# The first attention's transfers in another order: the second batch's spill behind the first row maxima

## The chip, the cores and the metric

The kernel runs on the 8 cores of one Trainium2 chip, and every core runs the same program on its own copy of the inputs. The time is that of the slowest core in microseconds, from one launch. TensorE (PE) multiplies matrices, VectorE (DVE) and ScalarE (ACT) work on elements, GpSimd (POOL) helps, and SyncE (SP) issues the transfers, which 16 DMA engines carry out.

## The reference

Four blocks follow each other; each normalises `x`, runs one attention and one feed-forward part, and adds their gated product. Only the first attention is touched: 16 heads of width 8, 2 batches of 1024 tokens, causal, each query seeing itself and 64 tokens back.

```python
xn = _layernorm(x, axis=-1)
qkv = (x @ w_qkv).reshape(B, S, 3, N_HEADS, D_K)      # x is xn here
q = _apply_rope(q)
k = _apply_rope(k)
allowed = (j <= i) & (j >= i - WINDOW)
scores = jnp.einsum('bhqd,bhkd->bhqk', q, k) * D_K ** (-0.5) + bias
attn = jax.nn.softmax(scores, axis=-1)
out = jnp.einsum('bhqk,bhkd->bhqd', attn, v)
return out @ w_o
```

## The kernel before

`projections` and `split` make the queries and keys of all 16 heads, 512 tokens at a time, and cut each float32 value into three bfloat16 parts (high, middle, low). The parts lie in SBUF in `parts`, carved by `prep_buffers`. A head's rows must then stand in other partitions than those in which they were made, and each part is needed more than once, so they go through DRAM:

- `spill(b, g0, g1)` writes head groups g0 to g1 of batch b to the DRAM tensor `parts`, with 3 transfers for the queries and 3 for the keys (L567). The sum of one call's sizes is what it moves.
- `fill(s)` reads one step's rows back into slot `s % 3` of `B.Q` and `B.K`, with 4 transfers (L584). A step is four heads of one batch; steps 0 to 3 are batch 0, steps 4 to 7 batch 1.
- `max_rows(i)` sends item i's row maxima, split in two parts `B.hi` and `B.lo`, into two rows of the queries' slot (L596), again 4 transfers.

In this attention an item is a step, and there are eight. For each item TensorE first computes the scores whose maxima VectorE takes (`ring_use`, L826 with the masks L834 and L837), nine uses to an item, the ninth a transpose of the maxima (L818). ScalarE copies them out (`high`, L1382), VectorE takes the remainder (`low`, L1781), and SyncE sends the rows. Then TensorE computes the logits with the maxima already subtracted (`logits`, L859 with masks L864), ScalarE takes exponentials (L1410) into `B.PT`, TensorE multiplies them with the values (`weigh`, L890), and ScalarE takes the sums into `B.o` (`take`, L1392). Among the 16 logits of an item stand the ring uses of the item after it and the first use of the item after that; `a.sent` says behind which logit each stands. Only the first of these waits for a `fill` (`kq`, one semaphore per slot).

All of SyncE's transfers go to one queue in the order of the code. The order of SyncE in `attention` is `spill(0, 0, 1)`, `fill(0)`, six transfers of ones (L629), `spill(0, 1, 4)`, `spill(1, 0, 4)`, `fill(1)`, `fill(2)`, and then per item `max_rows` and later fills.

`parts` ends up over `B.PT` and `B.o`: `prep_at` is where `PT` begins, three scratch areas of 1024 words lie in front of `parts`, `PT` has 4096 words, and so the first 1024 words of `parts` lie in `PT`. That is why ScalarE waits for all 12 spills of both batches (the counts `parts` and `other_parts`) ahead of its first exponential:

```python
b.PT = c.f32(8 * BL).rearrange("p (s n) -> p s n", s=8)
b.o = c.f32(a.halves * 4 * a.batches * a.queries).rearrange("p (h g t) -> p h g t", h=a.halves, g=4)
```

```python
if s == 1:
    sp.wait_ge(*e["parts"](16 * 6 * 2))
```

The second snippet stands in `fill`: it holds SyncE at `fill(1)` until both spills of batch 0 have landed. The other two attentions that use these functions have `batches == 1`.

Of the kernel before, what the change touches and what calls it, by code (L numbers as in the profile page):

```python
# [16 lines left out]
BL = 512  # L17
# [206 lines left out]
def build(nc, w, out):  # L224
    with ExitStack() as ctx:
# [106 lines left out]
        c = Carver()  # L332
# [3 lines left out]
        c = Carver(c.at)  # L336
# [6 lines left out]
        def prep_buffers(a, at):  # L343
            c = Carver(at)
            held = a.batches * SEQ
            return (c.f32(2 * BL).rearrange("p (x t) -> p x t", x=2), c.f32(2 * BL).rearrange("p (x t) -> p x t", x=2),
                    c.f32(2 * BL).rearrange("p (x t) -> p x t", x=2),
                    c.bf16(3 * 2 * held).rearrange("p (x r t) -> p x r t", x=2, r=3))
        PB0 = prep_buffers(A0, prep_at)

        for l in range(DEPTH):
            c = Carver()
# [9 lines left out]
        c = Carver(BF.work_at)  # L362
# [6 lines left out]
        c = Carver(a1_weights)  # L369
# [5 lines left out]
        c = Carver(3 * TOK)  # L375
# [11 lines left out]
        c = Carver(ARENA - F1_WEIGHTS)  # L387
# [3 lines left out]
        c = Carver()  # L391
# [14 lines left out]
        c = Carver()  # L406
# [139 lines left out]
        def _(sp):  # L546
# [6 lines left out]
            def attention(a, e, B, meanwhile=()):  # L553
# [6 lines left out]
                def spill(b, g0, g1):  # L560
                    rows = slice(g0 * a.heads * a.width, g1 * a.heads * a.width)
                    for x, runs in enumerate((Q_SPILL, K_SPILL)):
                        sp.wait_ge(*pr["lo"](1 + max(i for i, (y, n) in enumerate(a.pieces) if y == x and n // SB == b)))
                        t = slice(b * SEQ, b * SEQ + (a.queries, SEQ)[x])
                        for i, n, p, step in runs:
                            part = parts[rows, x, p:p + n, t] if step else parts[rows, x, p:p + 1, t].broadcast_to((rows.stop - rows.start, n, t.stop - t.start))
                            sp.dma_start(copies[x][rows, i:i + n, t], part).then_inc(e[("parts", "other_parts")[b]].sem, 16)  # L567


                def fill(s):  # L570
                    b, g4 = divmod(s, 4)
                    if s >= a.slots:
                        sp.wait_ge(*e["summed"]((s - a.slots + 1) * a.packs * len(a.items) // a.steps))
                    if s == 1:
                        sp.wait_ge(*e["parts"](16 * 6 * 2))
                    if s == 4:
                        sp.wait_ge(*e["other_parts"](16 * 6))
                    for r in range(a.tiles):
                        h = g4 * a.heads + a.head(r, 0)
                        heads = slice(h, h + a.chunks) if a.halves == 2 else slice(h, h + a.heads - r, a.tiles)  # L580
                        at = slice(a.span * r, a.span * r + a.rows)
                        for x, into in enumerate((B.Q, B.K[:, :, :, r])):
                            t = slice(b * SEQ, b * SEQ + (a.queries, SEQ)[x])
                            sp.dma_start(into[at, s % a.slots], spread[x][heads, :, t].rearrange("c r t -> r c t")) \  # L584
                              .then_inc(e["kq"][s % a.slots].sem, 16)
# [42 lines left out]
                        row = a.max_row(r)  # L628
                        sp.dma_start(B.K[row:row + 2, s, :, r], w["one_rows"][:, 0:a.chunks]).then_inc(e["ones"].sem, 16)  # L629
                spill(0, 1, 4)  # L630
                for b in range(1, a.batches):
                    spill(b, 0, 4)
                for s in range(1, a.slots):
                    fill(s)
                for i in range(len(a.items)):
                    max_rows(i)
                    done = a.after_rows.get(i - 1)
                    if done is not None:
                        write_back(done)
                    if i in a.after_rows:  # L640
                        gather(a.after_rows[i])
                    s, qbs = a.items[i]
                    if qbs[0] == 0 and s >= 1 and s + a.slots - 1 < a.steps:
                        fill(s + a.slots - 1)
                    if i == 2:
                        for group in meanwhile:
                            fetch(group)
                    if done is not None:
                        spread_out(done)
# [636 lines left out]
        def _(act):  # L1286
# [72 lines left out]
            def tiled(a, e, B, after_values=None, after_maxima=None, first_lists=None, softened=None):  # L1359
# [25 lines left out]
                def take(i, q):  # L1385
                    s, qbs = a.items[i]
                    b, g = divmod(s, 4)
                    half, qb, segs, first, last = a.quads[qbs][q]
                    f = i * a.fills + sum(x[4] for x in a.quads[qbs][:q])
                    act.wait_ge(*e["summed"](i * a.packs + q + 1))  # L1390
                    t = slice(b * a.queries + qb * a.block, b * a.queries + (qb + 1) * a.block)
                    act.activation(B.o[:, half, g, t], bank[a.sum_banks[f % len(a.sum_banks)]][:, 0:a.block], ACT.Copy).then_inc(e["taken"].sem, 1)  # L1392

                high(0)
                if after_maxima:
                    after_maxima()
                act.wait_ge(*e["parts"](16 * 6 * 2))
                if a.batches > 1:
                    act.wait_ge(*e["other_parts"](16 * 6))
                for i in range(len(a.items)):  # L1400
                    quads = a.quads[a.items[i][1]]
                    for q in range(a.packs):
# [1073 lines left out]
```

## Time and profile before

| | |
|---|---|
| median of 3 runs | 1360.02 us (1349.67 to 1367.24) |
| profiled execution | 1349.59 us |
| its span on the slowest core (core 2) | 1347.9 us |
| spans of the 8 cores | 1334.9 to 1347.9 us |
| busy: PE, DVE, ACT, POOL | 75%, 58%, 44%, 18% of the span |

Every row below is of the profiled execution, whose time stands 1.7 us above its span and 10.4 us under the median of the three runs. Busy shares are means over some thirty stages. The first attention takes about 180 us of the span, from 56 to 235 us.

### The profile page before, as it was taken

How to read it: one execution, taken by the hardware profiler on the slowest of the kernel's cores; microseconds unless marked ns; L12 is line 12 of the kernel's file. 1: busy time of each engine (PE TensorE's matmuls, PEld its weight loads, DVE VectorE, ACT ScalarE, POOL GpSimd, SP SyncE). 2: the span in 40 equal slices, each digit the busy share in tenths (PEclk: the TensorE clock that was granted, in tenths of full speed). 3: DMA queues.
4: the chain of work that ended last, by engine and by line, in shares of the span. 5: the costliest groups of instructions: out<-in, count | busy, mean ns of one | idle time of the engine just before them, and what ended most of it. 6: DMA issues, size and time to landing. Idle time of an engine off the chain costs nothing.

```text
span 1347.9 us, 22273 instructions; the slowest of 8 cores (1334.9 to 1347.9 us)
## 1 busy us (share of the span) xinstructions
PE 1011.7 (75%) x8578; PEld 551.5 (41%) x8590; DVE 776.9 (58%) x1540; ACT 597.4 (44%) x1448; POOL 240.5 (18%) x251
## 2 busy tenths in 40 slices
PE   5658995948858995895987587998497436597986
PEld 2336662335345333633633253222145334382333
DVE  2834530955945476485444655774947991556741
ACT  3325561545645455554533502676331002333675
POOL 4000111710900063072003001223200004000001
PEclk9779997979979988896777676998796557695998
DMA  3636320340340035024040160101000003120000
GB/s 97 175 86 173 86 63 32 73 112 1 87 121 2 1 77 120 13 68 116 2 152 0 22 143 1 25 2 34 17 1 2 1 2 140 30 77 1 16 11 20
DMA packets 45149, 74.28 MB, mean 55 GB/s; under 512 B 13291, under 2 KB 17556, under 8 KB 44276
## 3 DMA queue, kind: packets, MB, share of 16 engines
q1 hardware_dynamic: 45044, 72.86, 20.6%
q8 instruction: 68, 1.11, 0.4%
q14 instruction: 37, 0.30, 0.1%
HBM read 36.05 MB, written 11.72 MB: 35 GB/s over the span
## 4 chain that ended last, share of the span: by engine, by line
PE 47%; DVE 21%; SPq 10%; DMA 8%; ACT 7%; issue 6%; POOL 1%; ACTq 0%; PEld 0%; DVEq 0%; PEldq 0%
SPq L675 6%; PE psum L890 5%; PE psum L859 5%; DVE arena L1905 4%; PE psum L826 4%; DMA arena<-dens 3%; DVE m_part L1761 3%; DVE arena L1887 2%; PE psum L1027 2%; DMA arena<-arena 2%; PE psum L771 2%; PE psum L756 2%; PE psum L1043 2%; PE psum L1051 2%; PE psum L1045 2%
## 5 line engine op out<-in xcount | busy, mean ns | idle before, releaser
L1410 ACT ACTIVATE arena<-psum 128x512 f32<-128x512 f32 (+4 forms) x416 | 205.9, 548 | 132.7 <-PE psum L859 63.4
L1761 DVE TENSOR_REDUCE m_part<-psum 128x2 f32<-128x1024 f32 (+1 forms) x128 | 146.9, 1185 | 46.8 <-PE psum L826 33.6
L859 PE MATMUL psum<-arena 128*128 128x192 bf16 (+4 forms) x724 | 134.7, 284 | 26.1 <-DMA arena<-arena 13.8
L2333 POOL TENSOR_TENSOR arena<-arena 128x512 f32<-128x512 f32 x64 | 107.7, 1696 | 260.6 <-DVE arena L1905 260.1
L890 PE MATMUL psum<-arena 128*32 128x256 f32 (+3 forms) x1472 | 104.0, 395 | 25.1 <-POOL arena L2318 21.5
L1348 ACT ACTIVATE arena<-psum,arena 128x128 f32<-128x128 f32 x256 | 90.9, 426 | 26.0 <-DVE arena L1716 26.0
L859 PEld LDWEIGHTS psum<-arena 128*128 128x128 bf16 x736 | 56.6, 100 | 109.9 <-ACT arena L1410 53.6
L826 PE MATMUL psum<-arena 48*128 48x192 bf16 (+5 forms) x576 | 81.6, 327 | 24.6 <-DVE arena L1781 6.6
L1905 DVE SCALAR_TENSOR_TENSOR arena<-psum,arena 128x512 f32<-128x512 f32 x128 | 87.0, 744 | 17.1 <-ACT arena L1492 14.2
L739 PE MATMUL psum<-arena 64*64 64x128 f32 x1024 | 48.1, 342 | 55.9 <-DMA arena<-arena 40.1
L1755 DVE TENSOR_REDUCE m_all<-psum 128x4 f32<-128x768 f32 (+1 forms) x64 | 58.2, 918 | 51.1 <-PE psum L837 51.0
L704 POOL TENSOR_TENSOR arena<-arena 128x1024 f32<-128x1024 f32 (+1 forms) x13 | 20.7, 1601 | 370.5 <-DMA arena<-dens 370.5
L1713 DVE TENSOR_REDUCE arena<-psum 128x8 f32<-128x1024 f32 x32 | 39.2, 1224 | 68.6 <-PE psum L743 68.3
L1014 PE MATMUL psum<-hT,arena 128*128 128x512 f32 x128 | 62.7, 613 | 6.6 <-DVE hT L1853 5.0
L2318 POOL TENSOR_SCALAR_AFFINE_SELECT arena<-arena 128x128 f32<-128x128 f32 x128 | 37.3, 314 | 167.1 <-ACT arena L1410 167.1
L1348 ACT ACTIVATION_READ_ACCUMULATOR arena<-psum,arena 128x1 f32 x256 | 66.4, 267 | 0.0
L739 PEld LDWEIGHTS psum<-arena 64*64 64x64 f32 x1024 | 38.2, 172 | 68.0 <-issue 38.1
L1173 PE MATMUL psum<-arena 128*128 128x16 bf16 x1536 | 41.1, 171 | 29.1 <-issue 28.3
L890 PEld LDWEIGHTS psum<-arena 128*32 128x32 f32 x1472 | 37.4, 110 | 57.4 <-issue 33.0
L1492 ACT ACTIVATE arena<-psum 128x1024 f32<-128x1024 f32 x32 | 32.8, 1023 | 54.1 <-PE psum L1014 54.1
L1173 PEld LDWEIGHTS psum<-arena 128*128 128x128 bf16 x1536 | 40.6, 100 | 32.7 <-issue 32.5
L1887 DVE SCALAR_TENSOR_TENSOR arena<-arena 128x1024 f32<-128x1024 f32 x32 | 49.2, 1539 | 4.7 <-POOL arena L2333 3.5
(268 smaller groups left out, 1866.7 us busy)
## 6 DMA issues: line engine op xcount, KB each, us to landing
arena<-arena SPq DMA_DIRECT2D x256, 64.0 KB, 2.0
arena<-parts SPq DMA_DIRECT2D x48, 192.0 KB
arena<-arena SPq DMA_DIRECT2D x60, 128.0 KB, 2.4
arena<-dens SPq DMA_DIRECT2D x10, 512.0 KB
arena<-in_f_w SPq DMA_DIRECT2D x2, 2048.0 KB
parts<-arena SPq DMA_DIRECT2D x5, 576.0 KB, 4.6
arena<-in_f_tab SPq DMA_DIRECT2D x1, 2048.0 KB
parts<-arena SPq DMA_DIRECT2D x10, 192.0 KB, 4.1
```

The costliest lines, as they stand in the source:

```text
L675: sp.dma_start((BF.Q, BF.K)[x][row:row + 32, 2 * four + h // 2, blk(n)], staged[32 * h:32 * h + 32, i % 4, half, :]) \
L739: pe.matmul(dst[HALF * h:HALF * h + HALF, r * BL + g * P:r * BL + (g + 1) * P].rearrange("p (k x) -> p k x", k=2), BF.Q[rows, g, u * P + H ...
L826: mm = pe.matmul(dst[:, at:at + x1 - x0], B.Q[a.key_rows(h, False), slot, c, qt * P:(qt + 1) * P], keys_of(h, False, slot, c, slice(x0, x1 ...
L859: mm = pe.matmul(dst[:, at:at + q1 - q0], keys_of(r, True, slot, c, slice(kt * P, (kt + 1) * P)), B.Q[a.key_rows(r, True), slot, c, base + ...
L890: mm = pe.matmul(dst[r, q0:q1], B.V[:, b, g, kt, r], p, start=first and k == 0, stop=last and k == len(segs) - 1, skip_group_check=True)
L1173: mm = pe.matmul(bank[2 * v + q][:, at_s * 2 * KEY_LOW:(at_s + 1) * 2 * KEY_LOW], onea[:, v, t, :, e], onew[:, x, v, t, :, e], start=(x == ...
L1348: act.activation(BF.P[:, u % 4, r, g, :], score_ring[u % 2][:, r * BL + g * P:r * BL + (g + 1) * P], ACT.Exp, bias=BF.low[:, u, r, g:g + 1 ...
L1410: act.activation(B.PT[:, n % 8, 0:cols], bank[a.logit_banks[n % len(a.logit_banks)]][:, 0:cols], ACT.Exp, scale=a.scale) \
L1761: dve.tensor_reduce(row[:, h0:h1 + 1:h1 - h0], score_ring[r % 2].rearrange("p (r x) -> p r x", r=2)[:, :, 0:x1 - x0], AX_X, ALU.max).then_ ...
L1887: dve.scalar_tensor_tensor(out=staged[:, i % 4], in0=inverse[:, i % 2].unsqueeze(1).broadcast_to((P, 2, BL)), scalar=1e12, in1=by_cos[:, i ...
L1905: dve.scalar_tensor_tensor(out=into, in0=bank[2 * (i % 2) + half], scalar=V[:, 2 * x + half:2 * x + half + 1], in1=table, op0=ALU.mult, op ...
L2333: pool.tensor_tensor(by_cos[:, i % 2, half], by_cos[:, i % 2, half], by_sin[:, i % 2, half], op).then_inc(e["sum"].sem, 1)
```

## The change

In the first attention, SyncE sends `fill(1)` and the first item's maxima rows ahead of the second batch's spill, and `fill(2)` behind that spill. The third scratch area of `prep_buffers` is twice as large there, so that `parts` begins where `PT` ends. ScalarE's wait for all spills moves from ahead of the first exponential to ahead of the first copy into `B.o`. For the other two attentions (one batch) the order and the waits are as before.

```diff
-                    c.f32(2 * BL).rearrange("p (x t) -> p x t", x=2),
+                    c.f32(2 * BL + (2 * BL if a.batches > 1 else 0))[:, 0:2 * BL].rearrange("p (x t) -> p x t", x=2),
...
                 spill(0, 1, 4)
-                for b in range(1, a.batches):
-                    spill(b, 0, 4)
-                for s in range(1, a.slots):
-                    fill(s)
+                fill(1)
+                if a.batches == 1:
+                    fill(2)
                 for i in range(len(a.items)):
                     max_rows(i)
+                    if i == 0 and a.batches > 1:
+                        spill(1, 0, 4)
+                        fill(2)
...
                     act.wait_ge(*e["summed"](i * a.packs + q + 1))
+                    if a.batches > 1 and f == 0:
+                        act.wait_ge(*e["parts"](16 * 6 * 2))
+                        act.wait_ge(*e["other_parts"](16 * 6))
...
-                act.wait_ge(*e["parts"](16 * 6 * 2))
-                if a.batches > 1:
-                    act.wait_ge(*e["other_parts"](16 * 6))
+                if a.batches == 1:
+                    act.wait_ge(*e["parts"](16 * 6 * 2))
```

SyncE's queue at the place where the order changes, the difference of the two. L567 is a spill's transfer (96 partitions are groups 1 to 3 of batch 0, 128 the whole of batch 1), L584 a fill's, L596 one of the maxima rows.

```order
 L567 DMA parts<-arena 96x3x1024
 L567 DMA parts<-arena 96x1024
+L584 DMA arena<-parts 48x2x1024 x4
+L596 DMA arena<-arena 2x8x128 x4
 L567 DMA parts<-arena 128x3x1024
 L567 DMA parts<-arena 128x2x1024
```

The second fill and the first rows now stand ahead of the six transfers of 128 partitions. A second piece of the same difference shows the end of that spill.

```order
 L567 DMA parts<-arena 128x3x1024
 L567 DMA parts<-arena 128x1024
-L584 DMA arena<-parts 48x2x1024 x8
-L596 DMA arena<-arena 2x8x128 x8
+L584 DMA arena<-parts 48x2x1024 x4
+L596 DMA arena<-arena 2x8x128 x4
 L584 DMA arena<-parts 48x2x1024 x4
 L596 DMA arena<-arena 2x8x128 x4
```

One fill of four transfers and the second item's rows are left behind it. On TensorE nothing moves. Its order, in both kernels, where the third step's keys are first read, among the first item's logits (kernel before, with the waits):

```order
L859 MATMUL psum<-arena 128x64 [waits att_probs]
L859 MATMUL psum<-arena 128x192 x2
L864 MATMUL psum<-w_masks,w_identb 128x64
L864 MATMUL psum<-w_masks,w_identb 128x192 x2
L826 MATMUL psum<-arena 128x128 [waits att_kq2,att_maxed]
L826 MATMUL psum<-arena 128x128 x3
```

`att_kq2` is the semaphore of slot 2, which `fill(2)` raises; this product stands in the same row of TensorE's order as before, while the fill that it waits for has moved in SyncE's. ScalarE in the changed kernel, in its first item (L1414 is the exponential, L1397 the copy into `B.o`):

```order
L1414 ACTIVATE arena<-psum 128x192 [waits att_logits] x4
L1414 ACTIVATE arena<-psum 128x448 [waits att_summed,att_logits] x4
L1397 ACTIVATE arena<-psum 128x512 [waits fprep_moved0,att_parts,att_summed]
L1414 ACTIVATE arena<-psum 128x320 [waits att_summed,att_logits]
L1384 ACTIVATE arena<-psum 32x128 [waits att_scored]
```

The waits on `att_parts` and on `fprep_moved0` (the name under which `other_parts` is counted) stand at the first copy, behind twelve exponentials.

## Rows read from the trace of the kernel before

**Rows 1.** All cores: span, mean granted clock of TensorE.

```profile
core 0: 1347.7 us, clock 0.838
...
core 2: 1347.9 us, clock 0.837
```

**Rows 2.** The page: shares of the chain that ended last.

```profile
PE 47%; DVE 21%; SPq 10%; DMA 8%; ACT 7%; issue 6%; POOL 1%; ACTq 0%; PEld 0%; DVEq 0%; PEldq 0%
```

**Rows 3.** The chain in order of time, core 2: start us, us, what.

```profile
74.28 0.50 SPq L596
74.82 6.12 DMA arena<-arena
81.03 0.58 PE psum L859 x3
...
129.51 3.83 DMA arena<-arena
```

**Rows 4.** SyncE's queue in order of time: start, length, line, transfer, count.

```profile
47.65 1.82 SPq L584 DMA_DIRECT2D arena<-parts  x4
...
53.69 13.91 SPq L567 DMA_DIRECT2D parts<-arena  x12
67.65 5.41 SPq L584 DMA_DIRECT2D arena<-parts  x8
73.10 26.62 SPq L596 DMA_DIRECT2D arena<-arena  x8
```

**Rows 5.** All engines around the start of the first item, core 2; idle in brackets.

```profile
69.40 0.28 DVE L1781 SCALAR_TENSOR_TENSOR arena<-psum,arena 32x128 bf16<-32x128 f32 x1 [0.75 <-ACT arena L1382]
...
81.03 0.58 PE L859 MATMUL psum<-arena 128*128 128x192 bf16 x3 [11.96 <-DMA arena<-arena]
```

**Rows 6.** Windows of one microsecond: TensorE busy, its clock, DMA share, GB/s.

```profile
54.00:55.00 1.00, 1.00 (x5) 0.50 0.41 127
55.00:56.00 1.00, 1.00 (x6) 0.50 1.00 285
...
64.00:65.00 1.00, 0.78 (x8) 1.00 1.04 395
...
69.00:70.00 1.00, 0.07 (x1) 0.94 1.04 371
70.00:71.00 1.00, 0.00 (x0) 0.50 0.92 201
...
79.00:80.00 1.00, 0.00 (x0) 0.50 0.60 99
```

**Rows 7.** Transfers issued 40 to 100 us: count, KB each, median us to landing.

```profile
arena<-parts SPq DMA_DIRECT2D x12, 192.0 KB
parts<-arena SPq DMA_DIRECT2D x2, 768.0 KB, 6.4
```

**Rows 8.** The page: transfers of the whole program, the small SBUF copies.

```profile
arena<-arena SPq DMA_DIRECT2D x256, 64.0 KB, 2.0
```

**Rows 9.** TensorE in order of time: the only 128-column key product there.

```profile
93.21 0.29 PE L826 MATMUL psum<-arena 48*128 48x128 bf16 x4
```

**Rows 10.** ScalarE in order of time, 60 to 120 us.

```profile
82.16 0.60 ACT L1410 ACTIVATE arena<-psum 128x512 f32<-128x512 f32 x1 [12.79 <-PE psum L864]
...
96.14 0.59 ACT L1392 ACTIVATE arena<-psum 128x512 f32<-128x512 f32 x1
```

**Rows 11.** Windows around a later stop of TensorE, same columns.

```profile
131.00:132.00 1.00, 0.57 (x16) 1.00 0.51 164
...
135.00:136.00 1.00, 1.00 (x9) 0.50 0.88 205
...
137.00:138.00 1.00, 1.00 (x8) 0.50 0.51 82
...
139.00:140.00 1.00, 1.00 (x15) 1.00 0.25 90
```

**Rows 12.** TensorE on core 0, its first product of logits.

```profile
82.17 0.58 PE L859 MATMUL psum<-arena 128*128 128x192 bf16 x3 [12.41 <-DMA arena<-arena]
```


## The prediction

> **What bounds the kernel now.** I read the cores first, since the slowest one is the time: cores 2 and 0 end within 0.2 us of each other [rows 1], so a gain has to be there on both. The shares of the chain that ended last come next. TensorE has 47% of it, SyncE's issuing 10% and the transfers 8% [rows 2]; the program has some thirty stages, and the change touches the opening of one. So I read that opening in the chain in order of time [rows 3]: SyncE issues until 74.82, a transfer of maxima rows takes 6.12 us to land, and TensorE starts the first logits at 81.03. What that start waits for is seen best on the engine that makes the rows: VectorE has them ready at 69.68 (69.40 + 0.28), and TensorE has stood idle for 11.96 us [rows 5]. SyncE only comes to them at 73.10, since 12 spills (13.91 us) and 8 fills (5.41 us) stand ahead of them in its queue [rows 4]. And they land late because the engines are full with what is ahead: in windows of 1 us the DMA share is about 1 from 55 us on and falls to 0.60 at 79 to 80, so the backlog ends at 79.6, and the rows are in 1.3 us later [rows 3, 6]. The opening is bound by transfers, about 11.3 us from rows made to rows used.
>
> **What is in that backlog.** A fill is four transfers of 192 KB, 0.79 MB. The largest spill of 128 partitions is 768 KB for three parts [rows 7]; by the shapes in SyncE's order the six of batch 1 are then 3.15 MB, and those of groups 1 to 3 of batch 0, with 96 partitions, 2.36 MB. Together with two fills that is 7.08 MB between 54.75 (the share of the window 54 to 55 is 0.41, that of the next 1.00, [rows 6]) and 79.6. The rate falls from 371 to 201 GB/s at 70.0 [rows 6]. I take that for the border of spills and fills: 5.51 MB of spills in 15.25 us (361 GB/s), and 1.57 MB of fills in 9.6 us, 4.8 us each.
>
> **The change part by part.**
>
> *SyncE's order.* The smaller spill is unchanged: 2.36 MB from 54.75 at the early rate of about 300 GB/s (285 at 55 us, [rows 6]) lasts to 62.6, and 1.3 us more for the landing gives 63.9. Here the wait in `fill(1)` now bites, with nothing behind it but the rows, which are not ready before 69.68. Its four issues take 1.82 us on a queue that isn't full [rows 4], its data flow from 65.2 to 70.0. `max_rows(0)` is then issued as VectorE ends, at 69.7; the fourth transfer begins 1.7 us after the first (73.10 to 74.82, [rows 3, 4]), at 71.4. How long it takes to land without a backlog the trace doesn't show for this line; small SBUF copies take 2.0 us [rows 8], the backlogged one took 6.12 [rows 3]. I take 2.1, as the queue ahead is empty, and the first logits start at 73.6 instead of 81.03: **7.4 us earlier**. The other end is 77.5, 3.5 us earlier.
>
> The Trainium skill, "DMA: Bandwidth & Descriptors", section "Queues, rings and completion order", says that a semaphore write lands after every earlier write of its DMA engine; by that the rows wait for `fill(1)` and not for the spill issued behind them, which speaks for 73.6. No row here shows small rows ahead of a spill.
>
> *The spill that moved* (six issues, 7.9 us of the 13.91 at the full queue's pace) now runs beside the first item. Issued from 71.9, flowing from 73.0 (1.1 us after the first issue, as 53.69 to 54.75), it lasts 8.7 us at 361 GB/s, to 81.7, and has landed at 83.0.
>
> *`fill(2)`* is behind it: 4.8 us more of flow, to 86.5, and 1.3 for the landing, 87.8. Who waits for it? TensorE's first product with slot 2, which in the trace is at 93.21 to 93.27, the one with 128 columns [rows 9], 12.2 us after the start at 81.03. From a start at 73.6 it is due at **85.8**. So TensorE stands for **2.0 us** in the middle of item 0, and everything behind that product in its queue stands too (the logits, the value products and so ScalarE). In the kernel before `fill(2)` was in before the item began, hence no row of this wait. Bounds: at 389 to 395 GB/s for the spill the stall is 1.3 us, at 300 it is 3.8; zero if `fill(2)` flows at twice its rate.
>
> *The clock.* TensorE's clock was at 0.50 when the item began and would be again, in both orders, so that part cancels. A stop inside the item is new. The nearest row is a stop ahead of the fourth item, where TensorE did nothing from 131.6 until another set of maxima rows had landed at 133.3, 1.7 to 1.8 us (busy 0.57 of 131 to 132; 129.51 + 3.83, [rows 3, 11]): the granted clock then was 0.50 (1.2 GHz instead of 2.4) at 135 to 138 and 1.00 at 139, some 3.3 us at half speed with TensorE busy throughout, **1.7 us lost**. I charge it in full, as the stop has the same length; its other end is nothing.
>
> *ScalarE's wait.* Moved to the first copy, which stands 15.1 us after the start (96.14, [rows 10]), thus at 88.7 or later; the second spill has landed at 83.0. Cover of 5.7 us: no cost. Were it gone, TensorE's next block would wait for the bank that this copy empties. Ahead of the first exponential (82.16) the old wait cost nothing either, as ScalarE waited 12.79 us for the logits, but it would in the new order: 83.0 against about 74.7. The removed overlap with `PT` is what lets the item start at all.
>
> *The second item's rows* are made 16.6 us after the start, at 90.2; SyncE has issued `fill(2)` by 83.3. No cost. The weights fetched in item 2 keep their place relative to the item.
>
> **The sum**: 7.4 − 2.0 − 1.7 = 3.7 us earlier from item 0 on. Behind that the items follow each other by engines' waits, each shifted by the same amount, and the stage ends in a barrier; I find no transfer that stays fixed in time. Core 0, with its first logits at 82.17 and the same 12 us of standing [rows 12], gains about as much. So the profiled execution of 1349.6 (span 1347.9 and 1.7 around it) would become 1345.9. It stands 10.4 us under the median of the three runs. The three and the profiled one lie at 1349.6, 1349.7, 1360.0 and 1367.2: the median 1360.0 and the middle of the four, 1354.8, are both fair; I take the mean, 1357.4, less 3.7: **1353.7 us**. The move is 0.3%; 2% (27 us) is about what a measurement can tell from no change.
>
> **The rivals.**
>
> 1. *`fill(2)` comes in time* (no stall, clock stays up): 7.4 us earlier, 1350.0. For it: the spill alone flows at 390 GB/s in the second half of the backlog, and a 2.0 us shorter path is enough. Against it: 201 GB/s and less as soon as fills flow [rows 6]. The Trainium skill, "DMA: Bandwidth & Descriptors", section "Anatomy of one DMA", fits a transfer issued from GpSimd at about 2.0 us plus its bytes at 436 GB/s, an estimate of 3.8 us for `fill(2)` instead of 6.1 us, released at 85.5, which is this rival's case. The trace's fills don't run at that rate.
>
> 2. *The rows are caught by the spill behind them* and land after 6 us as before: start at 77.4, product due at 89.6, `fill(2)` in at 87.8, no stall. 3.6 us earlier, 1353.8. For it: the 6.12 us row. Against it: that row's backlog was ahead, not behind.
>
> 3. *Slower: `fill(2)` takes over.* Spill and fill, 3.94 MB, would have to reach TensorE after 91.5 (85.8 + 7.4 − 1.7), which needs the pair to flow at 228 GB/s or less, against 290 as the sum has it. If reads from DRAM stall behind the writes and the whole runs at the fills' 164 to 201 GB/s, take 200: 19.7 us from 73.0, released at 94.0, 8.2 us of stall and the clock's 1.7. That is 2.5 us slower than before, 1359.9. Against it: the spills' 361 GB/s were reached with a fill's traffic behind them in the same queue.
>
> 4. *It doesn't do what it says*: SyncE's block at `fill(1)` lasts beyond 69.7, since spill and fill land late, and pushes the rows. It has 5.8 us of room (63.9 to 69.7), so that is a small case; I leave it in the 3.5 us end of the first step.
>
> **How the numbers follow.** Forecast (stall of 1.3 to 3.8 us, gain 1.9 to 6.1) 0.60; rival 1 0.13; rival 2 0.13; rival 3 0.10; the rest, one core or another stage moving the other way, 0.04. The range takes the fastest execution less the largest gain, 1349.6 − 7.4 = 1342.2, and the slowest less the forecast's, 1367.2 − 3.7 = 1363.5; rival 3's 1359.9 is inside. Every case is within 2%: faster 0.02, same 0.96, slower 0.02, where the ends are left to the scatter of the runs, 1.3% between the lowest and the highest.
>
> **What would show it.** The first logits at 73 to 75 on core 2; SyncE's four rows of L596 at 69.7; then an idle time of about 2 us on TensorE ahead of the 128-column key product, put down to a transfer from `parts`; a granted clock of 0.50 for some 3 us behind it; the first copy into `o` waiting for its sums and not for a transfer; item 1 beginning 3 to 4 us earlier than before. Wrong would be: a first start later than 77.5 (the rows' landing), a stall over 4 us (the rates), a copy that waits for the spill, or an item 1 earlier with an end of the span that isn't (a fixed time behind it that I haven't seen).

## The result, and the profile after

| | before | after |
|---|---|---|
| median of 23 runs | 1349.67 us | 1344.2 us |
| profiled execution | 1349.59 us | 1342.13 us |
| span of its slowest core | 1347.9 us (core 2) | 1340.4 us (core 6) |

The ratio is 0.9957, with a 95% interval of 0.9938 to 0.9977: 3.1 to 8.4 us faster, 5.8 in the middle. (Executions in which the cores of one die ran at a lower clock are left out of every ratio here; medians hold them.) The 23 runs of before have a median 10.4 us below that of the three shown ahead of the prediction.

The cores, which answer to [rows 1], span and mean clock:

```profile
core 0: 1338.0 us, clock 0.854
...
core 2: 1321.2 us, clock 0.857
...
core 6: 1340.4 us, clock 0.851
```

The slowest is now core 6; core 2, the slowest of before, is 27 us shorter. So single cores can't be compared by their spans from one execution to the next; what the change did is read inside the stage. The chain's shares, which answer to [rows 2]:

```profile
PE 45%; DVE 21%; SPq 12%; DMA 8%; ACT 7%; issue 6%; POOL 1%; PEld 0%; PEldq 0%; ACTq 0%; DVEq 0%
```

TensorE lost two points of the chain and SyncE's issuing gained two. I would not read more into it, as the chain runs through another core. The opening shows the change itself. SyncE's queue on core 6, answering to [rows 4] (start, length, line, transfer, count):

```profile
54.60 6.33 SPq L567 DMA_DIRECT2D parts<-arena  x6
64.60 1.72 SPq L584 DMA_DIRECT2D arena<-parts  x4
69.90 2.21 SPq L596 DMA_DIRECT2D arena<-arena  x4
72.16 5.87 SPq L567 DMA_DIRECT2D parts<-arena  x6
78.07 3.46 SPq L584 DMA_DIRECT2D arena<-parts  x4
```

The smaller spill takes 6.33 us to issue, SyncE waits for its landing until 64.60, sends `fill(1)`, waits for VectorE until 69.90, sends the rows, and only then the second batch's spill and `fill(2)`. The spill of batch 1 is issued in 5.87 us, not at the full queue's pace. VectorE's `low` on the same core, then TensorE, answering to [rows 5, 9] (L861 is the first product of logits, L828 the product with the third step's keys; brackets are the idle time before it and what ended it):

```profile
69.59 0.28 DVE L1785 SCALAR_TENSOR_TENSOR arena<-psum,arena 32x128 bf16<-32x128 f32 x1 [0.75 <-ACT arena L1384]
...
94.53 0.28 DVE L1785 SCALAR_TENSOR_TENSOR arena<-psum,arena 32x128 bf16<-32x128 f32 x1 [4.21 <-ACT arena L1384]
```

```profile
73.30 0.58 PE L861 MATMUL psum<-arena 128*128 128x192 bf16 x3 [4.04 <-DMA arena<-arena]
...
88.97 0.29 PE L828 MATMUL psum<-arena 48*128 48x128 bf16 x4 [3.24 <-DMA arena<-parts]
```

The rows are ready at 69.87 and used at 73.30, 3.4 us later, where core 2 had taken 11.35 before. Then TensorE stands 3.24 us for keys that come from `parts`: a wait that the trace of before doesn't have. In windows of 1 us on core 6 (TensorE busy, clock, DMA share, GB/s), answering to [rows 6, 11]:

```profile
73.00:74.00 1.00, 0.70 (x6) 0.50 0.93 344
...
79.00:80.00 1.00, 1.00 (x12) 0.70 1.15 309
...
81.00:82.00 1.00, 0.98 (x14) 1.00 0.91 86
...
86.00:87.00 1.00, 0.00 (x0) 1.00 0.71 211
87.00:88.00 1.00, 0.00 (x0) 1.00 0.30 104
...
90.00:91.00 1.00, 1.00 (x11) 0.50 0.00 0
...
93.00:94.00 1.00, 1.00 (x14) 0.87 0.00 0
```

The engines start on the spill at 73 and move 301 to 373 GB/s until 80; from 81 to 88, with the end of the spill and the fill together, they move 86 to 285 GB/s. TensorE's clock is 0.50 (1.2 GHz) when the item starts, comes back to 1.00 (2.4 GHz) near 79.6, stays at 1.00 through the stop, falls to 0.50 at 90 with TensorE at work again, and is back at 0.87 in 93. On core 2 the stop was 2.15 us and the clock didn't fall:

```profile
84.00:85.00 1.00, 0.00 (x0) 1.00 0.18 31
...
88.00:89.00 1.00, 1.00 (x16) 1.00 0.00 0
```

ScalarE's first copy into `o` (L1397), which carries the moved wait, stands directly behind an exponential (no idle in brackets), answering to [rows 10]:

```profile
93.08 0.59 ACT L1397 ACTIVATE arena<-psum 128x512 f32<-128x512 f32 x1
```

When the spill it waits for had landed is told by the spill's own six transfers (first and last issue, then the time from issue to landing: least, median, most):

```profile
L567 SPq DMA_DIRECT2D parts<-arena x6: 406/1112/1269, 72.2 to 76.8; - x6
...
DMA to landing us min/median/max: 4.4/7.5/10.1
```

The last, issued at 76.8, has landed by 86.9, 6.2 us ahead of the copy and 2.1 us ahead of the keys.

What the stage gained is best seen from one row per item on every core, the start of VectorE's `low` (L1781 before, L1785 after, 8 per attention). A "step" is the time from one to the next; "end" is from the last one to ScalarE's first output of the projection, and the last column from the first `low` to the next stage's first write of `hT`. Means of the eight cores of the profiled execution, in us; the names of the experiments are those of the next section:

| kernel | step 1 | 2 | 3 | 4 | 5 | 6 | 7 | end | first low to next stage |
|---|---|---|---|---|---|---|---|---|---|
| before | 29.7 | 15.0 | 16.0 | 20.3 | 15.1 | 15.4 | 12.6 | 20.5 | 171.3 |
| after | 24.9 | 15.0 | 16.2 | 20.0 | 15.0 | 15.3 | 12.6 | 20.5 | 165.0 |
| again | 24.5 | 15.0 | 16.1 | 20.1 | 15.1 | 15.3 | 12.6 | 20.5 | 165.7 |
| place_only | 30.3 | 15.0 | 15.9 | 20.6 | 15.0 | 15.5 | 12.6 | 20.5 | 171.4 |
| order_only | 30.2 | 15.0 | 16.2 | 22.7 | 15.2 | 15.3 | 12.6 | 20.5 | 173.5 |
| fill2_first | 21.1 | 15.6 | 15.9 | 22.6 | 15.2 | 15.4 | 12.6 | 20.5 | 164.6 |
| parts_away | 20.1 | 15.1 | 16.1 | 21.8 | 15.1 | 15.3 | 12.6 | 20.5 | 163.1 |
| weights_apart | 23.7 | 20.9 | 23.1 | 15.1 | 15.1 | 15.2 | 12.6 | 20.5 | 171.8 |
| f2_weights_apart | 20.3 | 21.4 | 23.7 | 15.3 | 15.1 | 15.2 | 12.6 | 20.5 | 169.3 |
| all_three | 19.7 | 21.4 | 23.3 | 15.1 | 15.0 | 15.3 | 12.6 | 20.5 | 168.3 |
| tables_late | 24.8 | 15.0 | 16.3 | 15.2 | 15.1 | 15.2 | 12.6 | 28.7 | 166.6 |
| best | 19.8 | 15.0 | 16.0 | 15.2 | 15.0 | 15.3 | 12.6 | 28.4 | 161.8 |
| weights_ahead_of_keys | 39.7 | 15.6 | 15.6 | 15.8 | 15.6 | 15.7 | 12.7 | 20.5 | 176.5 |
| tables_halved | 20.0 | 15.0 | 16.1 | 17.0 | 18.2 | 15.6 | 12.6 | 20.5 | 161.4 |

The first step lost 4.8 us and the whole stretch 6.3, against 5.8 measured for the whole program. The rest of the 6.3 lies mostly behind the column "end" (1.4 us); `again` doesn't repeat it (0.3 us), so only the first step is the change's for certain. Of the other steps one stands out: the fourth, 17.1 to 24.3 us before and 16.5 to 23.5 after, core by core. It waits for the fourth item's rows, which the next stage's weights hold up. After, on core 6:

```profile
135.70 0.60 PE L861 MATMUL psum<-arena 128*128 128x192 bf16 x3 [6.11 <-DMA arena<-arena]
```

This wait is as long in both kernels, but differs by up to 7 us between cores; it is why core 6, with its 3 us gained in the first step (27.9 to 24.9) and 3.4 lost in the fourth (20.1 to 23.5), took no less time for the stretch than before.

### The profile page after: what moved, and what is told of

It is laid out like the page before. It is cut to its first block, busy times and chain, and to the rows that moved or that the text cites. A ratio compares the mean times of both kernels' runs of the same rounds, so it can differ in the third digit from the quotient of the medians.

```text
span 1340.4 us, 22285 instructions; the slowest of 8 cores (1321.2 to 1340.4 us)
## 1 busy us (share of the span) xinstructions
PE 1004.0 (75%) x8590; PEld 547.1 (41%) x8590; DVE 778.9 (58%) x1540; ACT 597.1 (45%) x1448; POOL 240.9 (18%) x251
## 4 chain that ended last, share of the span: by engine, by line
PE 45%; DVE 21%; SPq 12%; DMA 8%; ACT 7%; issue 6%; POOL 1%; PEld 0%; PEldq 0%; ACTq 0%; DVEq 0%
SPq L677 7%; PE psum L892 6%; PE psum L861 5%; PE psum L828 3%; DVE arena L1909 3%; DVE m_part L1765 3%; DMA arena<-dens 3%; DMA arena<-parts 2%; PE psum L1029 2%; PE psum L773 2%; PE psum L758 2%; DMA arena<-arena 2%; DVE arena L1891 2%; PE psum L1045 2%; PE psum L1053 2%
## 5 line engine op out<-in xcount | busy, mean ns | idle before, releaser
L1414 ACT ACTIVATE arena<-psum 128x512 f32<-128x512 f32 (+4 forms) x416 | 206.1, 548 | 137.2 <-PE psum L861 71.1
L861 PE MATMUL psum<-arena 128*128 128x256 bf16 (+3 forms) x736 | 139.1, 288 | 25.5 <-DMA arena<-arena 14.3
L861 PEld LDWEIGHTS psum<-arena 128*128 128x128 bf16 x736 | 57.0, 100 | 106.6 <-ACT arena L1414 54.0
L828 PE MATMUL psum<-arena 48*128 48x192 bf16 (+5 forms) x576 | 81.3, 326 | 24.6 <-DMA arena<-parts 9.9
L1909 DVE SCALAR_TENSOR_TENSOR arena<-psum,arena 128x512 f32<-128x512 f32 x128 | 87.0, 744 | 17.3 <-ACT arena L1496 14.4
L1350 ACT ACTIVATION_READ_ACCUMULATOR arena<-psum,arena 128x1 f32 x256 | 69.6, 283 | 0.0
L1175 PE MATMUL psum<-arena 128*128 128x16 bf16 x1536 | 40.8, 171 | 28.7 <-issue 27.9
```

The costliest lines, as they stand in the source:

```text
L828: mm = pe.matmul(dst[:, at:at + x1 - x0], B.Q[a.key_rows(h, False), slot, c, qt * P:(qt + 1) * P], keys_of(h, False, slot, c, slice(x0, x1 ...
L861: mm = pe.matmul(dst[:, at:at + q1 - q0], keys_of(r, True, slot, c, slice(kt * P, (kt + 1) * P)), B.Q[a.key_rows(r, True), slot, c, base + ...
L1175: mm = pe.matmul(bank[2 * v + q][:, at_s * 2 * KEY_LOW:(at_s + 1) * 2 * KEY_LOW], onea[:, v, t, :, e], onew[:, x, v, t, :, e], start=(x == ...
L1350: act.activation(BF.P[:, u % 4, r, g, :], score_ring[u % 2][:, r * BL + g * P:r * BL + (g + 1) * P], ACT.Exp, bias=BF.low[:, u, r, g:g + 1 ...
L1414: act.activation(B.PT[:, n % 8, 0:cols], bank[a.logit_banks[n % len(a.logit_banks)]][:, 0:cols], ACT.Exp, scale=a.scale) \
L1909: dve.scalar_tensor_tensor(out=into, in0=bank[2 * (i % 2) + half], scalar=V[:, 2 * x + half:2 * x + half + 1], in1=table, op0=ALU.mult, op ...
```

## The experiments

Each ratio is against runs of the kernel before on the same chip in the same hours.

### again: the changed kernel once more

No edit. 

> The changed kernel once more, beside the others of this group. Theory (rows land 9 us earlier, TensorE then stands 2 to 5 us for the third step's keys): ratio to the kernel before about 0.996, as measured. In its profile the first logits start at 71 to 75 us on each core, and TensorE stands for 2.2 to 4.8 us ahead of the 128-column key product. Rival (the gain lies elsewhere and the opening is not its source): the first step from the first item's low to the second item's low is not shorter than the 27.8 to 31.2 us of before.

Measured: 0.9967, interval 0.9937 to 0.9996. First step 22.2 to 26.4 us on the eight cores, none as long as before's shortest, 27.8, and a stop of 2.0 to 5.4 us ahead of the third step's keys. The result repeats, and the opening is its place.

### place_only

```diff
                 spill(0, 1, 4)
-                fill(1)
-                if a.batches == 1:
-                    fill(2)
+                for b in range(1, a.batches):
+                    spill(b, 0, 4)
+                fill(1)
+                fill(2)
...
-                    if i == 0 and a.batches > 1:
-                        spill(1, 0, 4)
-                        fill(2)
```

> Only the place of the parts and ScalarE's late wait are changed; SyncE's order is that of before. Theory: the first logits wait for the maxima rows behind 12 spills and 8 fills, at 81 to 87 us as before, so nothing is gained: ratio 0.999 to 1.001. Rival (ScalarE's wait for all spills ahead of its first exponential was the cause): faster by 3 to 6 us, ratio 0.996.

Measured: 1.0008 (0.9982 to 1.0035). TensorE on core 4:

```profile
81.75 0.58 PE L859 MATMUL psum<-arena 128*128 128x192 bf16 x3 [13.91 <-DMA arena<-arena]
```

The start at 81.75, 13.91 us idle for the rows, is that of before (81.0 to 86.7 us on its eight cores). ScalarE's wait was no cause by itself.

### order_only

```diff
-                    c.f32(2 * BL + (2 * BL if a.batches > 1 else 0))[:, 0:2 * BL].rearrange("p (x t) -> p x t", x=2),
+                    c.f32(2 * BL).rearrange("p (x t) -> p x t", x=2),
...
-                    if a.batches > 1 and f == 0:
-                        act.wait_ge(*e["parts"](16 * 6 * 2))
-                        act.wait_ge(*e["other_parts"](16 * 6))
...
-                if a.batches == 1:
-                    act.wait_ge(*e["parts"](16 * 6 * 2))
+                act.wait_ge(*e["parts"](16 * 6 * 2))
+                if a.batches > 1:
+                    act.wait_ge(*e["other_parts"](16 * 6))
```

> Only SyncE's order is changed; the parts lie over the probabilities as before, and ScalarE waits for all spills ahead of its first exponential. Theory: TensorE starts its first logits at 73, but after three of them stands until ScalarE may begin, when the second batch's spill has landed at 83 to 84, against 82 to 88 before; fill(2) lands in that time, so no stop later: gain of 0 to 3 us, ratio 0.998 to 1.000, worse than the whole change by 2 to 4 us. Rival (the place matters for nothing and the order is all): ratio 0.996 as the whole change, first exponential at 74.

Measured: 0.9999 (0.9977 to 1.0020). TensorE, then SyncE's spill of batch 1, then ScalarE (L1412 is its exponential), on core 2:

```profile
71.95 0.59 PE L861 MATMUL psum<-arena 128*128 128x192 bf16 x3 [4.03 <-DMA arena<-arena]
```

```profile
70.82 5.88 SPq L567 DMA_DIRECT2D parts<-arena  x6
```

```profile
85.08 2.32 ACT L1412 ACTIVATE arena<-psum 128x512 f32<-128x512 f32 x4 [16.86 <-DMA parts<-arena]
```

TensorE starts at 71.95, as in the whole change, but ScalarE may begin only at 85.08, after 16.86 us put down to a transfer into `parts`. So the spill took 14.3 us from its first issue to its landing. ScalarE's start is at 84.8 to 86.8 us on the eight cores, 1 to 3 us later than I had expected, and the first step is as long as before. Each half alone gives nothing that these intervals can show; the gain is in having both. The two halves are one edit: the order makes the rows early, the place lets ScalarE use them.

### fill2_first

```diff
                     if i == 0 and a.batches > 1:
-                        spill(1, 0, 4)
                         fill(2)
+                        spill(1, 0, 4)
```

> The third step's keys (fill(2)) are sent ahead of the second batch's spill, behind the maxima rows. Theory: fill(2) is issued from 72 to 74 us and lands near 79, before TensorE asks for it at 85.5 to 87, so the stop of 2.2 to 4.8 us is gone, and with it the half-speed stretch behind it: the first step takes 20.5 to 22 us instead of 22.3 to 26.0, the time falls by another 3 to 5 us, ratio to before 0.992 to 0.994. The spill then lands near 87, and the first copy into o, at 88 to 89, is the next thing late: if it waits, it costs 0 to 2 us. Rival (the stop is paid back later, since the fourth item waits for rows behind the weights whatever the time of the opening): the first step is shorter, but the time is that of the changed kernel, 0.996.

Measured: 0.9939 (0.9914 to 0.9964). TensorE on core 0, first logits and the product with the third step's keys:

```profile
73.49 0.59 PE L861 MATMUL psum<-arena 128*128 128x192 bf16 x3 [4.03 <-DMA arena<-arena]
...
85.80 0.29 PE L828 MATMUL psum<-arena 48*128 48x128 bf16 x4
```

The second has no idle time: the stop is gone, on all cores, and the first step is 20.1 to 21.8 us. What was next in line shows on ScalarE, whose first copy now waits for the spill, as the expectation had it:

```profile
90.37 0.60 ACT L1397 ACTIVATE arena<-psum 128x512 f32<-128x512 f32 x1 [1.54 <-DMA parts<-arena]
```

On three cores the second step took 16.4 to 16.5 us instead of 15.0, with the clock at 0.50 for part of it on core 0. The mean gain in step 1 over the changed kernel's two profiles is 3.9 and 3.4 us; a fourth step that was 2.6 us longer in this execution took most of it, so the stretch only fell by 0.4 to 1.1 us in the profile. The ratio isn't told apart from the changed kernel's, and so leaves the rival (the stop is paid back in the fourth item) standing. The stage speaks against it: `order_only` has as long a fourth step (22.7) without an early opening, and from `tables_late` to `best` (below), where the fourth step is 15.2 in both, the first step falls by 5.0 us and the stretch by 4.8.

### parts_away

On top of `fill2_first`: the parts over three buffers that only the first norm used.

```diff
-                    c.f32(2 * BL + (2 * BL if a.batches > 1 else 0))[:, 0:2 * BL].rearrange("p (x t) -> p x t", x=2),
-                    c.bf16(3 * 2 * held).rearrange("p (x r t) -> p x r t", x=2, r=3))
+                    c.f32(2 * BL).rearrange("p (x t) -> p x t", x=2),
+                    (Carver() if a.batches > 1 else c).bf16(3 * 2 * held).rearrange("p (x r t) -> p x r t", x=2, r=3))
...
-                    if a.batches > 1 and f == 0:
-                        act.wait_ge(*e["parts"](16 * 6 * 2))
-                        act.wait_ge(*e["other_parts"](16 * 6))
```

> The third step's keys ahead of the spill, and the parts laid over three buffers that are free by then instead of over the sums' buffer, so that ScalarE waits for no spill at all. Theory: in the kernel with the keys ahead of the spill ScalarE's first copy waited about 1.7 us for the second batch's spill on the cores where it landed late, and on those the next step took 16.4 instead of 15.0 us at half clock; both go, 1 to 3 us on half of the cores: first step 20 to 21 us everywhere, second 15.0; ratio 0.991 to 0.994, which may not be told from 0.9939. Rival (the wait is covered): the same steps as with the keys ahead alone.

Measured: 0.9924 (0.9886 to 0.9961). The first step is 20.0 to 20.2 us on every core and the second 15.0 to 15.2; ScalarE's first copy (L1394 here), on core 0, waits for nothing:

```profile
90.98 0.59 ACT L1394 ACTIVATE arena<-psum 128x512 f32<-128x512 f32 x1
```

### weights_apart, f2_weights_apart, all_three

The first is the changed kernel with the weights' groups moved, the others are `fill2_first` and `parts_away` with the same edit (and, in the last, a wait for the spill ahead of the weights, which overwrite the parts).

```diff
                     max_rows(i)
+                    if i in (1, 2):
+                        for group in (meanwhile[:2], meanwhile[2:])[i - 1]:
+                            fetch(group)
...
-                    if i == 2:
-                        for group in meanwhile:
-                            fetch(group)
```

> The changed kernel, with the next stage's weights sent elsewhere: the two smaller groups (1.6 MB) right behind the second item's maxima rows, the tables (2.1 MB) right behind the third item's, instead of all of them behind the third item's fill. Theory: the step from the third remaining item's low to the fourth's took 16.4 to 23.9 us in the profiles of the changed kernel against 15.0 to 15.3 for its neighbours, since that item's maxima rows land behind the weights; apart from them it takes 15.0 to 16 us on every core, 4 to 6 us less on average, ratio to before 0.990 to 0.993. The opening is as in the changed kernel, with its stop of 2 to 5 us. Rival (that step is long for another cause, as the clock or the reads of the sums): it stays at 16 to 24 us and the ratio at 0.996.

> The third step's keys ahead of the spill, and the weights apart, both together. Theory: the two gains lie in different items and add: first step 20.1 to 21.8 us, fourth step 15 to 16 us, ratio 0.987 to 0.990. Rival (a common limit behind them, or the weights now delay the fourth step's keys): ratio as with one of them alone, 0.992 to 0.994, with a new stop of TensorE for keys in the second item.

> Keys ahead of the spill, parts over the free buffers, weights apart. Theory: all three gains add, first step 20 to 21 us, fourth 15 to 16, ratio 0.985 to 0.989, the best of all. Rival: no better than the keys ahead and the weights apart without the parts' place.

Measured: 1.0038 (1.0013 to 1.0064), 0.9972 (0.9948 to 0.9996), 0.9971 (0.9953 to 0.9990). The fourth step did fall to 15.1, which shows that the weights make it long. But steps 2 and 3 rose by 6 and 7 us, since I had put the weights ahead of a fill, and all three ratios missed the gains expected. TensorE on core 0 of `weights_apart`, the products that need the fourth and the fifth step's keys:

```profile
109.45 0.40 PE L828 MATMUL psum<-arena 48*128 48x128 bf16 x4 [3.97 <-DMA arena<-parts]
```

```profile
132.94 0.40 PE L828 MATMUL psum<-arena 48*128 48x128 bf16 x4 [6.85 <-DMA arena<-parts]
```

The rival of `f2_weights_apart`, that the weights delay the keys, came true. My expectation had counted the rows behind the weights and not the fill, which is needed 12 us after an item's start, sooner than the next rows.

### tables_late, best

`tables_late` is the changed kernel, `best` (the name it ran under, not a verdict) `parts_away`, both with

```diff
                     if i == 2:
-                        for group in meanwhile:
+                        for group in meanwhile[:2]:
                             fetch(group)
                     if done is not None:
                         spread_out(done)
+                    if i == 6:
+                        for group in meanwhile[2:]:
+                            fetch(group)
```

> The changed kernel with one group of the next stage's weights, the tables (2.1 MB), sent in the seventh item, where no keys are filled any more; the other groups (1.6 MB) stay behind the third item's fill. Theory: weights cost nothing behind a fill as long as they are through before the next item's maxima rows; 1.6 MB are (about 5 us in 10 to 11), 3.7 MB are not. So the fourth step falls from 16.4 to 23.9 to 15 to 17 us, no other grows, ratio 0.990 to 0.993. Rival (any place costs its share): another step grows by as much, or the end of the attention, where each reading of the sums is waited for, ratio 0.996.

> Keys ahead of the spill, parts over the free buffers, and the tables in the seventh item. Theory: first step 20 us, fourth 15 to 17, ratio 0.986 to 0.990, the best of all so far (0.9924 with the parts away and the tables as before). Rival: as in the run before, the tables cost as much in the seventh item, 0.992.

Measured: 0.9998 (0.9954 to 1.0041) and 0.9959 (0.9914 to 1.0004), with wider intervals than elsewhere, as the runs of that group scattered more (before's median was 1357.11). The fourth step is 15.0 to 15.6 us on every core, but the end grew from 20.5 to 28.7 and 28.4. TensorE on core 4 of `best`, at the last item's first logits:

```profile
189.16 0.61 PE L864 MATMUL psum<-arena 128*128 128x192 bf16 x3 [6.23 <-DMA arena<-arena]
```

It stands 6.23 us for the last item's maxima rows, which are now the ones behind the tables; on every core of both runs there is such a wait of 4.6 to 7.5 us, and in the changed kernel none. The chain on the same core, which runs through another transfer behind the tables:

```profile
181.47 7.81 DMA dens<-arena
...
189.30 7.49 DMA arena<-dens
```

The inverted sums, 16 KB, took 7.81 us to land; in the changed kernel the same transfer took 1.74 (the read that follows took 8.84 us there, so it isn't the tables' doing). The rival is right here: gained in one place, spent in another.

### tables_halved

On top of `parts_away`: the small groups stay in the third item, the tables go in halves.

```diff
+                    if i == 3 and meanwhile:
+                        sp.dma_start(R["f0_near"], w["f0_near"]).then_inc(load_done["f0_tables"].sem, 16)
+                    if i in (3, 4) and meanwhile:
+                        half = slice(2 * (i - 3), 2 * (i - 2))
+                        sp.dma_start(R["f0_tab"][:, half], w["f0_tab"][:, half]).then_inc(load_done["f0_tables"].sem, 16)
```

> Keys ahead of the spill, parts over the free buffers, the small weight groups behind the third item's fill as before, and the tables in two transfers of 1 MB, each the last of the fourth and the fifth item's transfers. Theory (a transfer costs only what still flows when the next item's maxima rows, keys or sums are sent): an item's 15 us hold a fill of 4.8, a spread of about 1.5 and half the tables, 2.7 us, so all steps but the first are 15 to 16.5 us, the end of the attention is as without the tables (the last low to the first output 20 to 21 us), and the kernel is 4 to 6 us below the one with the parts away: ratio 0.987 to 0.991. Rival (weights cost their time wherever they are): one of the steps or the end takes 5 us more, ratio 0.992 to 0.993.

Measured: 0.9922 (0.9897 to 0.9947), not told apart from `parts_away`, and a little above the 0.987 to 0.991 expected, which the interval holds in part. Steps 4 and 5 together are 35.2 us instead of 36.9, so 1.7 us were won of the 6.8 by which the fourth stood above 15. On core 1 the rows that had waited in the fourth item wait in the fifth:

```profile
143.95 0.40 PE L866 MATMUL psum<-arena 128*128 128x192 bf16 x3 [3.46 <-DMA arena<-arena]
```

### weights_ahead_of_keys

```diff
                     if i == 0 and a.batches > 1:
                         spill(1, 0, 4)
+                        for group in meanwhile:
+                            fetch(group)
                         fill(2)
...
-                    if i == 2:
-                        for group in meanwhile:
-                            fetch(group)
```

> The changed kernel with all 3.7 MB of the next stage's weights sent between the second batch's spill and the third step's keys, to lengthen what fill(2) stands behind. Theory (each microsecond of queue ahead of fill(2) is a microsecond of TensorE's stop): at 300 to 400 GB/s the weights take 9 to 12 us, the stop grows from 2.2 to 5.4 to 12 to 17 us, first step 34 to 38 us; the fourth step, free of the weights, falls to 15 to 17, so the ratio is 0.998 to 1.004 against 0.996. Rival (the stop isn't made by the queue ahead but by the fill's own reads from memory): the stop stays under 6 us, and with the fourth step shorter the ratio is 0.990 to 0.993.

Measured: 1.0052 (1.0016 to 1.0088). TensorE on core 0:

```profile
70.31 0.59 PE L860 MATMUL psum<-arena 128*128 128x192 bf16 x3 [4.03 <-DMA arena<-arena]
...
98.52 0.40 PE L827 MATMUL psum<-arena 48*128 48x128 bf16 x4 [16.93 <-DMA arena<-parts]
```

The stop is 16.7 to 18.6 us on the eight cores, mean 17.6, 13.9 us more than in the changed kernel, for 3.7 MB of queue ahead (about 270 GB/s). I had expected 12 to 17, and a first step of 34 to 38 us where it took 39.7. The fourth step is free of weights, 15.0 to 17.3 us. So the queue ahead of `fill(2)` makes the stop; with the fill's own reads alone behind the rows (`fill2_first`) there is none.

## Why the prediction was right, and where its sizes were off

**The bound.** The opening was held by the queue ahead of the maxima rows. The rows landed, with nothing ahead, in time for TensorE to start 3.4 to 3.5 us after they were made, on all eight cores. The forecast had 3.9 (69.7 to 73.6). `place_only` and `order_only` show that both edits are needed for it.

**The size of that gain.** Forecast 7.4 us on core 2. There the time from rows made to rows used fell from 11.35 to 3.4 us, 7.9. On the other cores it fell by more: five of them had stood 14.2 to 15.7 us before, not 12, so the mean over the cores is 10.1. I had looked at the two slowest and said that they gain alike; the slowest core of the next execution was another one, so the mean was the number to take.

**The stop for the third step's keys.** Forecast 2.0 us, bounds 1.3 to 3.8. Core 2 has 2.15 us; the eight cores have 2.15 to 4.83, mean 3.6, four of them above my upper bound by up to 1.0 us. The missing 1.6 us have three parts, as means over the cores. The keys came 16.7 us after the spill's first issue, not 15.9. The first logits began 1.1 us after that issue, not 1.7, since the rows landed sooner. And the product was due 11.95 us behind them, not 12.2: on cores 0, 1 and 5 it was due after 11.3, as their clock was back at 1.00 some 4 us into the item and not 6, and these three have the longest stops. `parts_away`, where nothing waits for spill or keys, shows the price of the stop with what follows it: 4.4 to 4.8 us of the first step.

**How spill and fill share the queue.** Here the forecast read a row wrongly. It took the fall of the rate at 70.0 [rows 6] for the end of the spills. The twelve spills of before on core 2:

```profile
L567 SPq DMA_DIRECT2D parts<-arena x12: 395/1216/1697, 53.7 to 66.3; - x12
...
DMA to landing us min/median/max: 4.0/5.2/7.6
```

The last was issued at 66.3 and, with the longest time to landing, was in at 73.9, so spills still flowed beside the fills after 70.0. In the new order the spill took 14.3 us from its first issue to its landing (`order_only`) and 14.7 (core 6 of the changed kernel), where the forecast had 11.1; the keys then came 2.1 us behind it on core 6, where it had 4.8. The two errors nearly cancel in the sum, 16.7 against 15.9, which is luck: the split was wrong.

**The clock.** Forecast 1.7 us. The clock fell on seven cores, with stops of 2.40 to 4.83 us, and TensorE worked for 3.4 to 5.1 us at 0.50, 1.7 to 2.5 us lost; on core 2, after 2.15 us, it didn't fall. The mean of all eight is about 1.8, so the charge was right on average and not for the core that I had worked it out for. The row that I took it from had a stop of 1.8 us, shorter than core 2's, so the length of the stop alone doesn't tell whether the clock falls, and what does isn't shown here.

**The covers.** ScalarE's moved wait was covered, as said: by 6.2 us on core 6 against 5.7 on paper. But the spill landed some 3 us later than forecast, and the copy was as much later only because TensorE had stood for the keys. With `fill(2)` ahead of the spill the stop and with it the cover are gone, and the wait costs 1.5 us on core 0. The second item's rows were never late.

**The sum.** Forecast 3.7 us, measured 5.8 (3.1 to 8.4), in the stage 6.3 and 5.6 by the profiles. By the terms as means over the cores: 10.1 for the start, less 3.6 and 1.8, gives 4.7, beside the 4.8 us by which the first step fell. The mechanism was right, the first term 2.7 us too small for the mean of the cores and the stop 1.6 us too small; that they pull opposite ways brought the sum nearer than its terms, which is luck too. The forecast median of 1353.7 us against 1344.2 is another matter: 7.7 us of the difference come from the base, which I took at 1357.4 from four executions and which 23 runs put at 1349.67.

**The rivals.** Rival 1 (no stop) is what `fill2_first` makes true, not this change: the traces have the stop on all eight cores. The Trainium skill ("DMA: Bandwidth & Descriptors", "Anatomy of one DMA") fits a transfer issued from GpSimd at about 2.0 us plus its bytes at 436 GB/s, an estimate of 3.8 us for a fill of 0.79 MB. The traces don't bear it out for SyncE's fills: `fill(1)` on core 6, with nothing ahead of it, was first issued at 64.60 and still flowed at 69 to 70, over 4.4 us without the landing.

```profile
66.00:67.00 1.00, 0.79 (x9) 1.00 0.96 260
...
69.00:70.00 1.00, 0.26 (x1) 0.68 0.61 88
```

Rival 2 (rows caught by the spill behind them) fell: the start came after 3.4 to 3.5 us everywhere. Rival 3 (slower, the pair at 228 GB/s or less) fell too: 3.94 MB flowed from 73.1 to about 87.3 on core 6, some 277 GB/s. With 3.7 MB more ahead of the fill (`weights_ahead_of_keys`) its case does come about, and the kernel is slower than before. Rival 4 fell, as SyncE was through `fill(1)` at 66.3 and waited for VectorE.

**What I missed.** I wrote that the weights keep their place relative to their item, which they do, and didn't see that this item's wait is the largest thing left in the attention (5 us a core) and one reason why single cores of two profiles disagree by more than the change is worth.

**The best version.** `parts_away` (0.9924) and `tables_halved` (0.9922) beat the kernel before. That they beat the changed kernel too is seen in the stage (163.1 and 161.4 us against 165.0 and 165.7, and a first step of 20.1 and 20.0 against 24.9 and 24.5), not in the ratios, whose intervals overlap with 0.9938 to 0.9977.

## What to carry to other kernels

In one queue, order transfers by when somebody needs them, and write the due time of each beside its bytes: a 4 KB transfer behind megabytes is as late as they are. Moving an urgent transfer ahead only pays if the buffer that the moved ones read is clear of what may now start, and then the moved ones have a due time as well; the next gain here was to swap two of them. A bulk transfer has a price wherever it stands ahead of something that is due before it has flowed, so look for the item whose queue is empty longest. Splitting it won 1.7 us in the stage here, too little for the ratio to tell.

## What the runs showed of the hardware

- 3.7 MB of weights ahead of the keys lengthened the wait by 13.9 us, about 270 GB/s with all cores sending, where the spills of before ran at 285 to 395 GB/s in single microseconds [rows 6].
- Six cores stopped for 3.2 to 4.8 us and one for 2.40; all seven then had TensorE busy for 3.4 to 5.1 us at a granted clock of 0.50, so such a stop cost 0.4 to 0.7 of its length again. The eighth stopped for 2.15 us and kept 1.00. In `again` stops of 2.02 and 2.32 us kept 1.00 and those of 2.43 us and more did not, while in before a stop of 1.8 us was followed by 0.50 [rows 11].
- The end of a spill and the fill sent behind it overlap: on core 6 the last of the six spills landed 10.1 us after its issue and the fill was in 2.1 us later, where a fill with nothing ahead of it still flowed 4.4 us after its first issue.
- Cores that run the same program differ by up to 7 us in a single wait for a transfer behind 3.7 MB: 17.1 to 24.3 us for the fourth step before, 16.5 to 23.5 after.
